# Wavelet phases formed by TensorE in PSUM instead of by GpSimd in SBUF

### What does this kernel compute?

```python
center = byte_pos[None, :] + lp[..., 0] * 0.05
xd = continuous_positions[:, None, :] - center[..., None]     # (B, S, P)
amp_scale = sigmoid(lp[..., 2])
phase = lp[..., 3] * pi
for s in range(4):
    width = abs(lp[..., 1]) * multiscale_widths[s] + 1e-5
    z = xd / width[..., None]
    basis = exp(-0.5 * z * z) * cos(phase[..., None] + 2 * pi * z)
    basis_total += basis * amp_scale[..., None] * scale_weights[s] ** 2
field = einsum('bsp,bsd->bpd', basis_total, amps)
h = field + attention(layernorm(field))      # sigmoid scores, no softmax
out = h + ffn(layernorm(h))                  # 2 routed layers
```

### What does the change do?

The phase in turns is cut into bf16 pieces: positions and inverse widths into three each, the phase offset and the token's own term (inverse width times centre) into three. At the start GpSimd cuts all positions and the pieces go to a DRAM tensor; each row loads them onto partitions in four groups of 32 (one for each scale). TensorE multiplies the pieces into a two-bank PSUM pair, once with 17 rows that also add and take away a large constant (which rounds to whole turns) and once with 15 rows of the opposite sign, so that minus the fraction of a turn is left. ScalarE takes the sine from PSUM, two scales at a time. GpSimd's phases and sums, VectorE's distances, shifts and `keep` copy are gone; ScalarE squares position minus centre itself; the field takes all 16 products by matmul. `wave` and `prod` are single now, the parameters have three buffers. The second pair also holds the field's accumulator and one score bank, and the convolutions share one bank. Two copies from PSUM move from ScalarE to VectorE (`gate_taps`, `token_inputs`).

```diff
+        pair_a = bank("pair_a", 2)
+        pair_b = bank("pair_b", 2)
+        pairs = (pair_a, pair_b)
+        acc = pair_b[:, 0:S]
+        at = (at0[:], pair_b[:, S:PAIR])
...
@@ SyncE
+            def load_pieces(q):
...
+                if (q - 2).here:
+                    sp.wait_ge(phased, (q - 2).count(NPAIR))
+                for g in range(2):
+                    row = pieces[bass.ds(q.n, 1), g, :, :, :, :].rearrange("b a j t x -> (b a j) (t x)")
+                    for s in range(NSC):
+                        dst = rhs[q.r][g][s * GROUP + 1:s * GROUP + 1 + TAKEN, :, :].rearrange("p t x -> p (t x)")
+                        sp.dma_start(dst, row).then_inc(pieces_loaded[q.r], 16)
...
@@ GpSimd
+            cut_positions()
+            fill_sides()
...
+            def kappas(q):
...
+                pool.tensor_tensor(ncen[q.r][:], par[q.par][:, :, NCEN], bytepos, ALU.subtract).then_inc(ncen_made, 1)
...
+                pool.tensor_tensor(nm[:], ncen[q.r][:], mid[:], ALU.add).then_inc(nm_made, 1)
...
+                pool.tensor_tensor(kap[:], par[q.par][:, :, INV:INV + NSC],
+                                   nm[:].unsqueeze(2).broadcast_to([P, NT, NSC]), ALU.mult).then_inc(kap_made, 1)
...
+                rest = kap
+                for j, first in enumerate((0, 10, 11)):
...
+                    pool.tensor_copy(kp[:, :, :, first], rest[:]).then_inc(kap_cut, 1)
...
+                    if j < PIECES - 1:
+                        pool.tensor_tensor(krest[:], rest[:], kp[:, :, :, first], ALU.subtract).then_inc(kap_rest, 1)
+                    rest = krest
...
             def body(i):
-                for t in range(NT):
-                    sum_scales(i, t)
+                kappas(i + 2)
                 sum_experts(i - 1)
                 rstd(i - 1, mv2, ve2, rs2, aggr2, var2, rstd2)
-                for t in range(2):
-                    phase(i + 2, t)
                 rstd(i, mv1, ve1, rs1, aggr1, var1, rstd1)
                 field_norm(i)
-                for t in range(2, 4):
-                    phase(i + 2, t)
...
@@ ScalarE
+            def square(q):
...
+                for t in range(NT):
+                    act.activation(sq[:, t, :], posb[q.r][:], ACT.Square, bias=ncen[q.r][:, t:t + 1]).then_inc(square_done, 1)
+
+            def sine(q, pairs_now):
...
+                for k in pairs_now:
+                    t, s = k // 2, 2 * (k % 2)
+                    if (q - 1).here:
+                        act.wait_ge(prod_made, (q - 1).count(UNITS, 2 * k + 2))
+                    act.wait_ge(phased, q.count(NPAIR, k + 1))
+                    act.activation(wave[:, t, s:s + 2, :].rearrange("p s x -> p (s x)"), pairs[k % 2][:], ACT.Sin,
+                                   scale=TURN).then_inc(sin_done, 1)
...
             def body(i):
+                gate_exponent(i)
+                envelope(i, range(0, 3))
+                sigmoid(i - 1, 0)
+                envelope(i, range(3, 5))
+                sigmoid(i - 1, 1)
+                envelope(i, range(5, 8))
+                sigmoid(i - 1, 2)
+                envelope(i, range(8, 11))
+                sigmoid(i - 1, 3)
+                envelope(i, range(11, 16))
+                gelu1(i + 1)
+                square(i + 1)
+                gelu2(i + 1)
+                sine(i + 1, range(0, 4))
+                inputs(i)
+                sine(i + 1, range(4, 8))
...
@@ TensorE
+            def build_lt(q):
...
+                pe.matmul(fr[:], tabr[:].rearrange("c s g -> c (s g)"), hot[q.hot][0:NCLS, 3:3 + S], start=True, stop=False)
+                for t in range(NT):
+                    last = pe.matmul(fr[:, t * P:(t + 1) * P], kp[:, t, :, :].rearrange("p s g -> p (s g)"), identb[:],
+                                     start=False, stop=(t == NT - 1))
...
+
+            def phase(q, k):
...
+                t, s = k // 2, 2 * (k % 2)
...
+                if k == 1:
+                    if (q - 1).here:
+                        pe.wait_ge(ft_made, (q - 1).count())
+                    if (q - 2).here:
+                        pe.wait_ge(att_made, (q - 2).count(NT))
+                if k >= 2 or (q - 1).here:
+                    pe.wait_ge(sin_done, q.count(NPAIR, k - 1))
+                for g, rows in ((0, ROUNDED), (1, TERMS)):
+                    for h in range(2):
+                        top = (s + h) * GROUP
+                        last = pe.matmul(pairs[k % 2][:, h * S:(h + 1) * S], lt[q.r][top:top + rows, t * P:(t + 1) * P],
+                                         rhs[q.r][g][top:top + rows, t, :], start=(g == 0), stop=(g == 1))
+                last.then_inc(phased, 1)
...
+            def field(q, units):
...
+                for u in units:
+                    t, s = u // NSC, u % NSC
+                    if u == 0:
+                        pe.wait_ge(embg_made, q.count())
+                        pe.wait_ge(sin_done, q.count(NPAIR))
+                    pe.wait_ge(prod_made, q.count(UNITS, u + 1))
                     for h in range(2):
+                        last = pe.matmul(acc[h * D:(h + 1) * D, 0:HALF], embg[:, t, :], prod[:, t, s, h * HALF:(h + 1) * HALF],
+                                         start=(u == 0), stop=(u == UNITS - 1))
+                    last.then_inc(field_done, 1)
...
             def body(i):
+                score(i - 1, 2)
+                value(i - 1, 0)
+                field(i, range(0, 2))
                 turn_result(i - 2)
+                field(i, range(2, 3))
+                score(i - 1, 3)
+                value(i - 1, 1)
+                field(i, range(3, 5))
+                conv1(i + 1, range(0, 1))
+                field(i, range(5, 7))
+                value(i - 1, 2)
+                conv1(i + 1, range(1, 2))
+                field(i, range(7, 10))
+                value(i - 1, 3)
+                conv1(i + 1, range(2, 3))
+                field(i, range(10, 14))
                 turn_values(i - 1)
+                field(i, range(14, 16))
+                conv2(i + 1)
+                turn_field(i)
+                phase(i + 1, 0)
+                build_lt(i + 2)
+                phase(i + 1, 1)
+                conv3(i + 1)
+                gather(i + 3)
                 turn_tokens(i - 1)
+                phase(i + 1, 2)
+                turn_normed(i)
                 ffn_in(i - 1)
+                phase(i + 1, 3)
+                phase(i + 1, 4)
+                query(i)
+                phase(i + 1, 5)
                 ffn_layer(i - 1, 0)
+                phase(i + 1, 6)
+                turn_gate(i + 1)
+                phase(i + 1, 7)
+                score(i, 0)
                 ffn_layer(i - 1, 1)
+                score(i, 1)
                 ffn_out(i - 1)
```

More of the change, by code:

```diff
@@ L23 @@
 BLK = S // NBLK
-NSUM = 1
 NENV = 8
+NATT = 2
+NHOT = 3
+NPAR_RING = 3
 WROW = NL * HID + NL
 UNITS = NT * NSC
-EMB, CEN, PHI, INV, NHALF, AMP, NPAR = 0, 64, 65, 66, 70, 74, 80
-FIX = float(2 ** 24)
-TURN = float(np.nextafter(np.float32(2 * np.pi), np.float32(0))) / 2.0 ** 32
+PAIR = 2 * S
+NPAIR = UNITS // 2
+GROUP = 32
+PIECES = 3
+TAKEN = PIECES * PIECES
+EMB, NCEN, INV, NHALF, AMP, NPAR = 0, 64, 65, 69, 73, 78
+ROUND = float(3 * 2 ** 22)
+TERMS, ROUNDED = 15, 17
+TURN = -float(np.nextafter(np.float32(2 * np.pi), np.float32(0)))
 LN_EPS = 1e-5
@@ L50, in sem @@
             return ctx.enter_context(nc.semaphore(name))
+        pieces = nc.dram_tensor("pieces", (B, 2, PIECES, PIECES, NT, S), BF16).ap()
         cst = sb("cst", [P, NCONST])
         ident, bytepos, cls = cst[:, 0:P], cst[:, P:P + NT], cst[:, P + NT:P + NT + 1]
+        identb = sb("identb", [P, P], BF16)
+        mid = sb("mid", [P, NT])
+        nmid = sb("nmid", [P, 1])
+        side = sb("side", [P, 8])
         table = sb("table", [NCLS, NPAR])
         table_rest = sb("table_rest", [NCLS, NPAR])
-        table3 = sb("table3", [NCLS, 3, NPAR], BF16)
+        table3 = sb("table3", [NCLS, PIECES, NPAR], BF16)
+        turns = sb("turns", [NCLS, NSC + 1])
+        turns3 = sb("turns3", [NCLS, PIECES, NSC + 1], BF16)
+        tabr = sb("tabr", [NCLS, NSC, GROUP], BF16)
         lcs = sb("lcs", [NCLS, 4])
@@ L76, in bass_tower @@
         bos = sb("bos", [P, 1])
-        ones = sb("ones", [P, P])
         mhalf = sb("mhalf", [P, NT])
+        xq = sb("xq", [P, S])
+        pp = sb("pp", [P, 2, PIECES, S], BF16)
         xb = sb("xb", [P, XW], I32)
-        hot = sb("hot", [P, XW], BF16)
-        par = [sb(f"par{r}", [P, NT, NPAR]) for r in range(2)]
-        cen = [sb(f"cen{r}", [P, NT]) for r in range(2)]
+        hot = [sb(f"hot{r}", [P, XW], BF16) for r in range(NHOT)]
+        par = [sb(f"par{r}", [P, NT, NPAR]) for r in range(NPAR_RING)]
+        ncen = [sb(f"ncen{r}", [P, NT]) for r in range(2)]
+        nm = sb("nm", [P, NT])
+        kap = sb("kap", [P, NT, NSC])
+        krest = sb("krest", [P, NT, NSC])
+        kp = sb("kp", [P, NT, NSC, GROUP], BF16)
+        lt = [sb(f"lt{r}", [P, S], BF16) for r in range(2)]
```

(173 more changed lines are left out.)

304 lines of the change are left out of this document (115 added, 189 removed).

### What does the profiler show before the change?

One profiled execution on the slowest core, in us unless ns is written; L12 is line 12 of the kernel. 1 busy time (PEld: TensorE's weight loads), 2 busy tenths in 40 slices (PEclk: granted clock), 3 DMA queues, 4 the chain that ended last, 5 costly groups with the idle time before them and its releaser, 6 DMA issues.

```text
span 1384.9 us, 15008 instructions
## 1 busy us (share of the span) xinstructions
PE 1017.7 (73%) x4514; PEld 437.5 (32%) x4544; DVE 1171.4 (85%) x2068; ACT 912.3 (66%) x1125; POOL 1285.9 (93%) x907
## 2 busy tenths in 40 slices
PE   5277667768777777877787877787787778786586
PEld 1133323333333333333333333333333333333232
DVE  4979889889889889888888988888988888898772
ACT  2767666776666677676677666667766667766730
POOL 5998999999999999999999999999999999999750
PEclk9668887887777777777777777777777777777765
DMA  2000000000000000010001010000101000000000
GB/s 66 23 16 23 27 22 14 19 28 27 28 28 8 20 27 28 27 27 19 17 20 28 27 27 27 9 19 27 28 28 27 15 20 20 20 20 12 11 13 8
DMA packets 38112, 31.09 MB, mean 22 GB/s; under 512 B 21072, under 2 KB 29776, under 8 KB 38032
## 3 DMA queue, kind: packets, MB, share of 16 engines
q1 hardware_dynamic: 36528, 29.76, 7.7%
q10 hardware_dynamic: 1504, 0.38, 0.1%
HBM read 25.93 MB, written 4.19 MB: 22 GB/s over the span
## 4 chain that ended last, share of the span: by engine, by line
POOL 83%; issue 10%; PE 4%; DVE 3%; SPq 0%; POOLq 0%; DMA 0%; ACT 0%; DVEq 0%; ACTq 0%
POOL wave L338 48%; POOL prod L348 20%; POOL rs L315 5%; POOL prod L351 3%; POOL weff L362 3%; POOL ve L313 2%; POOL xc L324 1%; DVE prod L896 1%; PE ff L696 1%; PE at L650 1%; POOL xn L328 1%; PE ff L684 0%; PE cv L558 0%; PE fr L662 0%; DVE gate_d L872 0%
## 5 line engine op out<-in xcount | busy, mean ns | idle before, releaser
L338 POOL TENSOR_SCALAR wave<-xd,par 128x512 int32<-128x512 f32 x512 | 671.7, 1326 | 9.8 <-DVE xd L839 9.8
L896 DVE SCALAR_TENSOR_TENSOR prod<-wave,keep,env 128x512 f32<-128x512 f32 x512 | 499.5, 1015 | 21.8 <-ACT env L404 21.8
L474 ACT ACTIVATE wave<-wave 128x2048 f32<-128x2048 int32 x128 | 243.9, 1906 | 224.6 <-DVE wave L847 224.2
L348 POOL TENSOR_TENSOR prod<-prod 128x1024 f32<-128x1024 f32 x128 | 356.3, 2801 | 15.3 <-DVE prod L896 15.3
L404 ACT ACTIVATE env<-xd,keep 128x512 f32<-128x512 f32 x512 | 335.6, 710 | 0.4
L847 DVE TENSOR_SCALAR wave<-wave 128x2048 int32<-128x2048 int32 x128 | 217.7, 1702 | 1.3 <-POOL wave L338 1.3
L616 PE MATMUL acc<-prod,embg 128*64 128x256 f32 x512 | 95.8, 457 | 162.7 <-POOL prod L351 162.3
L650 PE MATMUL at<-qt,xt 64*128 64x512 f32 x256 | 179.4, 835 | 16.0 <-DVE qt L924 16.0
L449 ACT ACTIVATE att<-at 128x512 f32<-128x512 f32 x128 | 75.9, 593 | 105.7 <-PE at L650 77.4
L573 PE MATMUL cv<-h,w2s 128*64 128x256 f32 x640 | 121.9, 530 | 0.0
L662 PE MATMUL fr<-att,xn 128*64 128x256 f32 x512 | 121.9, 595 | 0.0
(11 more groups left out here) (95 smaller groups left out, 1450.9 us busy)
## 6 DMA issues: line engine op xcount, KB each, us to landing
wex<-in_wr SPq DMA_DIRECT2D x64, 129.0 KB, 2.0
xb<-in_x SPq DMA_DIRECT2D x64, 128.0 KB, 3.0
posb<-in_pos SPq DMA_DIRECT2D x32, 256.0 KB, 3.3
out_h<-res SPq DMA_DIRECT2D x32, 128.0 KB, 2.9
rid<-in_route SPq DMA_DIRECT2D x32, 0.0 KB
w2s<-in_w2t ACTq DMA_DIRECT2D x1, 160.0 KB, 2.2
wss<-in_ws ACTq DMA_DIRECT2D x1, 129.0 KB, 2.5
w1f<-in_w1e SPq DMA_DIRECT2D x1, 128.0 KB, 2.5
```

The source lines that it names most:

```text
L338: last = pool.tensor_scalar(wave[q.r][:, t, s, :].bitcast(I32), xd[q.r][:, t, :], par[q.r][:, t, INV + s:INV + s + 1], par[q.r][:, t, PHI: ...
L348: pool.tensor_tensor(prod[t][:, 0:2, :], prod[t][:, 0:2, :], prod[t][:, 2:4, :], ALU.add).then_inc(pair_summed, 1)
L474: act.activation(w, w.bitcast(I32), ACT.Sin, scale=TURN).then_inc(sin_done, 1)
L896: dve.scalar_tensor_tensor(out=prod[t][:, s, :], in0=wave[q.r][:, t, s, :], scalar=keep[:, t, AMP + s:AMP + s + 1], in1=env[u % NENV][:], ...
```

### How long did it take before?

| what | value |
|---|---|
| median of 3 runs (lowest to highest) | 1388.93 us (1382.03 to 1407.19) |
| profiled execution: its time, its span | 1387.02 us, 1384.9 us |
| mean granted TensorE clock | 0.751 |
| POOL busy | 1285.9 us (93%) |
| DVE busy | 1171.4 us (85%) |
| PE busy | 1017.7 us (73%) |
| ACT busy | 912.3 us (66%) |
| chain that ended last | POOL 83%, issue 10%, PE 4%, DVE 3% |

### Faster or slower?

The kernel now needs 19.6% more time.

The changed kernel takes 1659.83 us (median of 4 runs, 1644.45 to 1671.3) against 1385.48 us before (4 runs): a ratio of 1.196, 95% interval 1.183 to 1.209. It is slower by a fifth. The ratio leaves out the longest run of each kernel, which lies over 1.5% above the kernel's fastest. The profiled execution has a span of 1642.7 us.

A forecast was written before the change was run, and what follows sets the result against it. TensorE (PE) was to become the bound: 32 rows of about 39.5 us give 1264, the ends 73, and handling the positions some 12 more, together about 1349; predicted 1348 us, range 1265 to 1440.

The forecast's parts named there:

- GpSimd off the path: On GpSimd, phases and pair sums, 32.1 us of each row, go; at most 8.3 us stay, new constants may add 4.
- VectorE well below its former load: VectorE, busy 36.1 us a row, loses shift, distances and parameter copy, gains three small copies, falls well under 30 us.
- TensorE's work: Per row on TensorE, 31.5 us plus 6.7 for the field and 10.8 for phases and terms: 49 at clock 0.75.
- The clock: In the steady rows, TensorE's 49 us at mean clock 0.75 was taken to a row of about 39.5 us.
- The strongest way to a slower kernel: TensorE, waiting for ScalarE to free two phase banks, idles at low clock: row 44 us, kernel 1495; slower has chance 0.25.
- The ends: Outside the 32 rows: 73 us as before, and some 12 more for cutting, storing and reloading positions.

### Why was the prediction wrong?

**GpSimd off the path: right.** The prediction said that without phases and sums GpSimd would no longer set the pace. It is busy for 248.5 us instead of 1285.9 and has 6% of the chain that ended last. TensorE became the bound, as forecast, with 79% of it.

**VectorE well below its former load: right.** It fell from 1171.4 to 764.6 us. Part of that was not forecast: the 512 products, whose shape the change leaves as it is, went from 1015 to 745 ns each.

**TensorE's work: the direction right, the size too high.** It was put at 49 us a row at the clock of before, 0.75. One row of the changed kernel shows 43.1 us busy at a clock of 0.75. The field costs 10.0 us a row where 11.9 were forecast, the phases with their table of terms 9.3 where 10.8 were.

**The clock: this step failed.** The prediction took a row from 49 us of TensorE's work at a clock of 0.75 to 39.5 us, which asks for a clock of 0.93 (49 x 0.75 / 39.5). No run shows a row of 39.5 us, and nothing read from the kernel before shows a clock of 0.93: its stretches read 1.00 and 0.50, and the row's 39.5 us was the author's guess, with no working behind it. In the changed kernel, over 480 us of steady rows, TensorE was granted 0.72, though busy for 431 of them, and the row took 49.6 us. A mean of 0.93 came only with the waits filled (19 unread matmuls a row, 0.930 over the whole run), and there the row took 41.2 us. Busier on average is not the same as free of waits: each row still had TensorE waiting, in its own order, for the two layer norms on VectorE and GpSimd, and then for ScalarE's copy of the turned tokens; 138 us in the whole run. Behind these waits, which are for other engines and not for a DMA, the clock fell to 0.50 once in every row; in one row it stood there from 822 to 844 us, although TensorE was in flight without a break for the last 18 of these 22 us. At 1.00 they would be about 11, an estimate from the two readings (the query's two records, 1.96 us here at 0.50, took 1.07 at 1.00 with the waits filled), by which the clock alone takes more than the 8.6 us by which a row grew.

The main cause of the slower kernel is thus the half clock at which TensorE ran behind its waits, now that it set the pace. That was shown by filling just these waits: with 19 more matmuls a row whose results nobody reads, the kernel took 1391.57 us instead of 1659.83, at a clock of 0.95. That is 268 of the 274 us by which the change was slower. The unread matmuls keep TensorE busy for 137.5 us, as long as the waits that they fill, so the gain comes from the clock and not from less time spent in their places. The same 19 matmuls at a place where TensorE does not wait made it 1756.52 us, at a clock of 0.76. Filling only the waits for the layer norms gave 1554.12 us, only the one for the copied tokens 1516.74.

A mean clock hardly higher, 0.75 against 0.73, stood in the profile of the kernel before. There it cost little that could be seen, because GpSimd set the row (83% of the chain) and TensorE was busy for 31.5 of 41.0 us. The change handed the pace to TensorE, and with it the price of every wait.

**The strongest way to a slower kernel: near in kind, wrong in its wait and its size.** It was that TensorE, waiting for ScalarE to free the phase banks, idles at a low clock and the kernel takes 1495 us. By its own terms, 32 rows of 44 us and 85 us beside them, it comes to 1493 us. TensorE waited 0.8 us in the whole run for the sines to free a bank; the waits were those for the layer norms and, ahead of the query, for the copy of the turned tokens. Only the last, 54.3 us, hangs on ScalarE and its sines, in another way than was thought: ScalarE makes that copy behind its fourth sine, and for the phase of that sine it waited itself on TensorE, idle for 3.03 us up to 823.05 us in one row while the turned tokens were ready from about 820.8. Whether the copy ahead of that sine would take this wait away was not tried.

**The ends: too high.** 73 us and 12 more were forecast; outside of 32 rows of 49.6 us there are about 56 us. Cutting, storing and reloading the positions is not where the time went.

**What stays open.** Even at a clock of 0.95, and at 1.00 with 16 more unread matmuls a row (1390.84 us), the kernel only equals the one before. With the 19 alone TensorE is in flight for 454 of 480 us, about 4.3 us a row of it for the unread matmuls (137.5 us of busy time in 32 rows). With half of the field's matmuls left out, and no wait filled, the kernel took 1526.52 us, so the added work counts as well. Whether useful work moved into the waits would bring it below the kernel before was not tried, and how the rest divides between field and phases was not measured. Why a fallen clock stays down so long is open as well: it lasted 23 to 31 us in the steady rows of the changed kernel and 3 to 4 us in most rows with the waits filled, where other matmuls follow the wait that is left.

### What carries over to other kernels?

Before work is moved to TensorE because it has idle time, follow its order of instructions and look for what it will wait for: once it sets the pace, a wait can cost its own length and then, as here, a clock of 0.50 for what stands behind it. A mean clock in the profile of before is no price list, neither for what it costs now nor for what a busier TensorE will be granted (here 0.751 before and 0.728 after); read it stretch by stretch. Filling a wait with matmuls that nobody reads is a cheap test of how much of a time is clock: here it took off 16%. The same matmuls at a place without a wait are the control, here 97 us more.

### What did the runs show of the hardware?

The clock stayed at 0.50 for 18 us in which TensorE's records left no gap (18.00 us busy of 18.00). In the kernel whose waits were filled with unread matmuls nearly all of the same instructions ran at 1.00. How busy an engine's records look is thus no reading of its clock; the granted clock has its own column.

The phase matmuls took half as long as conv1's of as many columns. On the changed kernel's chain, at a clock of 1.00, four matmuls of 512 columns take 0.54 us when they are phases and about twice that when they are conv1's:

```profile
802.74 1.07 PE cv L669 x4
...
813.36 0.54 PE pair_a L652 x4
```

The phases of two scales use 17 or 15 rows each in different groups of 32 partitions, and the records of two neighbours start within 0.01 us of each other (at 813.29 and 813.30 us); conv1's start 0.2 to 0.3 us apart.

The products of VectorE became a quarter faster, 745 against 1015 ns, once GpSimd's large operations were gone. The trace of the kernel before points to the pair sums: of its 512 products the 98 that ran mainly beside one of GpSimd's sums took 1.68 us on average, the 397 mainly beside one of its phases 0.86, and the 14 beside no instruction of GpSimd 0.74. No run took the sums away alone.
